# Float softmax: maximum subtracted before the turn, exponential after it, row sums from a column of ones

**Profiler page.** The page is one execution under the profiler, slowest core; times in us unless marked ns, Lnnn a source line. Parts: engine busy times, 40 slices in busy tenths (PEclk is TensorE's granted clock), DMA queues, the critical chain, the costliest instruction groups (busy, mean ns, idle before and its releaser), DMA issues.

```text
span 184.4 us, 3784 instructions; the slowest of 8 cores (181.0 to 184.4 us)
## 1 busy us (share of the span) xinstructions
PE 157.9 (86%) x1319; PEld 116.9 (63%) x1319; DVE 135.1 (73%) x428; ACT 116.8 (63%) x394; POOL 39.9 (22%) x66
## 2 busy tenths in 40 slices
PE   1599999999978736968877998999997999899994
PEld 1185676765636612754546995899665667569893
DVE  5368999689977969789797777664839669993300
ACT  0505898259713899956945991279569429996340
POOL 6211002130023143521602441110141220110400
PEclk9969999999999995597899999999999999999999
DMA  5849651619962429300000000000000000000000
GB/s 103 206 97 302 225 194 48 198 51 293 316 256 79 166 68 338 109 0 4 0 0 2 5 0 0 0 4 2 0 4 0 0 0 5 0 4 0 0 28 28
DMA packets 7306, 14.44 MB, mean 78 GB/s; under 512 B 1016, under 2 KB 5624, under 8 KB 6904
## 3 DMA queue, kind: packets, MB, share of 16 engines
q1 hardware_dynamic: 6704, 13.85, 24.2%
q10 hardware_dynamic: 584, 0.36, 0.9%
HBM read 13.95 MB, written 0.26 MB: 77 GB/s over the span
## 4 chain that ended last, share of the span: by engine, by line
PE 53%; ACT 24%; DVE 15%; issue 3%; DMA 2%; POOL 2%; DVEq 0%
ACT prob L938 9%; PE ps L631 8%; PE ps L818 8%; ACT prob L935 8%; PE ps L801 6%; PE ps L670 5%; PE ps L749 5%; PE ps L734 4%; PE ps L833 4%; PE ps L768 4%; PE ps L684 2%; DVE neg_max_raw L1165 2%; DMA ident<-in_ident 2%; DVE probT L1216 2%; POOL rstd L1340 2%
## 5 line engine op out<-in xcount | busy, mean ns | idle before, releaser
L938 ACT ACTIVATE prob<-ps,neg_max 128x128 f32<-128x128 f32 x128 | 35.0, 412 | 2.5 <-DVE neg_max L1176 1.3
L935 ACT ACTIVATE prob<-ps,neg_max,d_score 128x128 f32<-128x128 f32 x64 | 28.4, 485 | 5.8 <-DVE neg_max L1174 5.7
L1165 DVE TENSOR_REDUCE neg_max_raw<-ps 128x4 f32<-128x512 f32 x40 | 26.3, 680 | 2.1 <-PE ps L734 1.7
L818 PE MATMUL ps<-hT,w 128*128 128x128 f32 x192 | 22.5, 276 | 0.5 <-ACT hT L911 0.5
L818 PEld LDWEIGHTS ps<-hT,w 128*128 128x128 f32 x192 | 22.0, 192 | 1.2 <-ACT hT L911 1.1
L1340 POOL TENSOR_TENSOR rstd<-moments,power 128x1 f32<-128x1 f32 x14 | 7.8, 558 | 59.0 <-DVE moments L1073 59.0
L749 PE MATMUL ps<-ident,prob 128*128 128x128 f32 x128 | 19.1, 281 | 1.3 <-ACT prob L938 1.1
L631 PE MATMUL ps<-hT,weights 128*128 128x128 f32 x128 | 18.3, 289 | 1.4 <-DVE hT L1148 0.9
L631 PEld LDWEIGHTS ps<-hT,weights 128*128 128x128 f32 x128 | 16.3, 197 | 4.1 <-DVE hT L1148 1.6
L749 PEld LDWEIGHTS ps<-ident,prob 128*128 128x128 f32 x128 | 14.0, 141 | 5.6 <-ACT prob L938 3.6
L1361 POOL TENSOR_TENSOR prob<-prob,prob_scale 128x512 f32<-128x512 f32 x12 | 12.6, 1047 | 20.6 <-DVE prob_scale L1189 20.6
(11 more groups left out here) (134 smaller groups left out, 274.2 us busy)
## 6 DMA issues: line engine op xcount, KB each, us to landing
weights<-in_attention_weights SPq DMA_DIRECT2D x5, 768.0 KB, 9.0
w<-in_L_xattn_ff_w SPq DMA_DIRECT2D x1, 2048.0 KB, 12.4
w<-in_L_xattn_w SPq DMA_DIRECT2D x2, 1024.0 KB, 11.0
rvec<-in_row_constants SPq DMA_DIRECT2D x1, 1664.0 KB, 10.3
weights<-in_attention_weights SPq DMA_DIRECT2D x48, 32.0 KB
w<-in_L_xattn_ff_w SPq DMA_DIRECT2D x1, 1024.0 KB, 17.1
weights<-in_attention_weights SPq DMA_DIRECT2D x2, 256.0 KB, 7.5
prob<-in_ctx SPq DMA_DIRECT2D x2, 128.0 KB, 5.3
```

Source lines behind the costliest of these rows:

```text
L818: last = pe.matmul(dst[:, j * S:(j + 1) * S], w1[f.index][:, kt, c0:c0 + P], hT[b][:, kt, :], start=(kt == 0), stop=(kt == KT - 1))
L935: last = act.activation(prob[b][:, h, :], src, ACT.Exp, bias=bias, scale=d_score[:, i:i + 1], accum_out=sums[b][:, h:h + 1])
L938: last = act.activation(prob[b][:, h, :], src, ACT.Exp, bias=bias)
L1165: dve.tensor_reduce(dst[b][:, hs], heads_of(chunk_bank(b, c)), AX_X, ALU.max, negate=True).then_inc(done[b], 1)
```

**Old kernel.**

| what | value |
|---|---|
| time, median of 3 runs | 186.52 us (185.89 to 187.62) |
| the profiled execution: its own time | 186.32 us |
| its span, slowest core (all: 181.0 to 184.4) | 184.4 us |
| TensorE matmul busy | 157.9 us (86%) |
| VectorE busy | 135.1 us (73%) |
| ScalarE busy | 116.8 us (63%) |
| GpSimd busy | 39.9 us (22%) |
| chain of waits by engine | PE 53%, ACT 24%, DVE 15%, issue 3%, DMA 2%, POOL 2% |

**Computes.**

```python
# attention 0; 4 and 5 are alike (4 without a mask, 5 with the causal one)
scores = jnp.einsum('bhqd,bhkd->bhqk', Q, K) * scale
scores = jnp.where(context_mask[:, None, None, :], scores, -jnp.inf)
attn = jax.nn.softmax(scores, axis=-1)
attn = jnp.nan_to_num(attn, nan=0.0)
out = jnp.einsum('bhqk,bhkd->bhqd', attn, V)
# attention 1
m = jnp.max(scores, axis=-1, keepdims=True)
e = jnp.exp(scores - m) * mask.astype(scores.dtype)
probs = e / (jnp.sum(e, axis=-1, keepdims=True) + 1e-09)
attn = jnp.einsum('bhqk,bhkd->bhqd', probs, vh)
```

**Patch.** In all four float attentions the maximum is taken off first, the turn comes next, and one exponential of 128 x 512 goes from PSUM straight to probT. Chunks 0 and 2 are lowered by one VectorE instruction (`shift`), chunks 1 and 3 by four ScalarE instructions (`slide`). In attention 1 the mask's weights are multiplied in place on GpSimd (`tint`, chunks 0 to 2) and VectorE (`tone`, chunk 3). All four now use the padded values with a column of ones; the result is transposed in 32 x 32 blocks by VectorE out of PSUM (`back`), inverted, multiplied (`share`) and transposed again by VectorE (`attend`). Gone are `total`, `spread`, `spin`, `spin_keep`, `settle`, `lift` and `att_keep`. The scaling at the end of the quantised attentions moves from VectorE to ScalarE. The whole schedule is a new one, with the fourteen unread products in it again; of it only the lines with the first feed-forward's Gelu are shown.

```diff
-        self.summed = not self.quantised and not self.weighted
+
+    def slid(self, c):
+        return not self.quantised and c in SLID
...
-    stages = ("mask1 mask3 mask0 mask2 score0 score1 max0 clamp0 exp0 max1 clamp1 exp1 flip0 max2 clamp2 evac0 exp2 "
-              "flip1 max3 clamp3 values0 evac1 exp3 flip2 values1 evac2 flip3 values2 evac3 values3").split()
-    left_out = {None: ["mask0", "mask1", "mask2", "mask3", "clamp0", "clamp1", "clamp2", "clamp3"], "batch": ["mask1", "mask2", "mask3"]}.get(p.mask, [])
-    stages = [stage for stage in stages if stage not in left_out]
-    if p.summed:
-        stages = [stage.replace("evac", "first") for stage in stages]
-        for c in range(NC):
-            stages.insert(stages.index("exp%d" % c) + 1, "total%d" % c)
-    return stages
+    stages = ("mask1 mask3 mask0 mask2 score0 score1 max0 shift0 max1 clamp1 slide1 flip0 max2 shift2 exp0 flip1 max3 clamp3 slide3 tint0 values0 exp1 tint1 "
+              "flip2 values1 exp2 flip3 tint2 values2 exp3 scale3 values3").split()
+    left_out = {None: ["mask0", "mask1", "mask2", "mask3", "clamp1", "clamp3"], "batch": ["mask1", "mask2", "mask3"]}.get(p.mask, [])
+    if not p.weighted:
+        left_out = left_out + ["tint0", "tint1", "tint2", "scale3"]
+    return [stage.replace("scale3", "tone3") for stage in stages if stage not in left_out]
...
 def settling(p):
 
     guard = ["denom"] if p.guard else []
-    if p.summed:
-        return [step + half for half in "01" for step in guard + ["inv_denom", "spread", "spin", "spin_keep", "settle"]]
-    return [step + half for half in "01" for step in ["lift", "back"] + guard + ["inv_denom", "share"]] + ["attend", "att_keep"]
+    return [step + half for half in "01" for step in ["back"] + guard + ["inv_denom", "share", "attend"]]
...
-1invert1 1scale0 1weigh0 1invert2 0up0 1clamp3 1round0 1scale1 1weigh1 0gelu0 0up1 0gelu1 1round1 0mix0 1scale2 0mix1
...
-1gelu0 1up1 1mix0 1gelu1 1mix1 1down0 1mix2 0total0 1mix3 0exp3 1down1 0total1 0total2 0total3 0flip0 1ff_sum 0flip1
...
+0k 1max3 1clamp2 1exp2 1invert1 1scale0 0gate0 0bias 0v_keep 1weigh0 0k_keep0 0k_keep1 1clamp3 0gate1 0up0 1exp3
+1scale1 0up1 0gelu0 1invert2 1round0 1weigh1 1scale2 1weigh2 1round1 1invert3 1round2 1flip0 1flip1 1press3 0mix0
+0mix1 0gelu1 1flip2 1round3 1evac0 0mix2 0down0 0mix3 1evac1 1flip3 1evac2 0down1 1values0 1evac3 0ff_sum 1values1
...
+0score1 1v_keep 1gate0 1gate1 0max0 1gelu0 0max1 1up0 0max2 0max3 1mix0 0shift0 1gelu1 1up1 1mix1 1mix2 0slide1
...
-                elif a.kv == "ctx" and ATTENTIONS[a.index - 1].summed:
-
-                    pe.wait_ge(inv_kept[b], HALVES * (SUMMED.index(a.index - 1) + 1))
+                elif a.kv == "ctx" and a.index - 1 in FLOAT:
+
+                    pe.wait_ge(exp_done[b], NC * (a.index - 1) + 2)
...
+                if a.kv == "ctx" and a.index - 1 in FLOAT:
+                    pe.wait_ge(exp_done[b], NC * a.index)
...
+                    pe.wait_ge(slid_down[b], SLIDDEN.index((a.index, c)) + 1)
                 else:
-                    pe.wait_ge(exp_done[b], NC * a.index + c + 1)
+                    pe.wait_ge(shifted[b], SHIFTED.index((a.index, c)) + 1)
...
             def values(t, c, b):
                 a = PASSES[t]
-                if a.taken_by_act(c):
-                    pe.wait_ge(probT_by_act[b], taken_before(a, c, True) + 1)
+                if a.quantised:
+                    pe.wait_ge(probT_taken[b], NC * QUANTISED.index(a.index) + c + 1)
+                elif not a.weighted:
+                    pe.wait_ge(exp_done[b], NC * a.index + c + 1)
+                elif c in WEIGHED_LATE:
+                    pe.wait_ge(toned[b], WEIGHED_LATE.index(c) + 1)
                 else:
-                    pe.wait_ge(probT_by_dve[b], taken_before(a, c, False) + 1)
+                    pe.wait_ge(tinted[b], c + 1)
                 if c == 0:
                     pe.wait_ge(v_ready[b], a.index + 1)
                 for slot in range(c * CH, (c + 1) * CH):
                     h = head_at(slot)
                     j = slot % CH
-                    if a.weighted:
+                    if not a.quantised:
                         last = pe.matmul(pv(b, c // 2)[j * STRIP:(j + 1) * STRIP, c % 2 * S:(c % 2 + 1) * S],
                                          v_float[b][:, h, :], probT[b][:, slot, :], start=True, stop=True)
                     else:
                         half, m = c // HC, c % HC
-                        last = pe.matmul(attT_out(a, b, half)[j * STRIP:(j + 1) * STRIP, :], v_pairs_of(a, b)[:, half, j, m * STRIP:(m + 1) * STRIP],
-                                         (probT_q if a.quantised else probT)[b][:, slot, :], start=(m == 0), stop=(m == HC - 1))
+                        last = pe.matmul(attT_out(b, half)[j * STRIP:(j + 1) * STRIP, :], v_pairs_of(a, b)[:, half, j, m * STRIP:(m + 1) * STRIP],
+                                         probT_q[b][:, slot, :], start=(m == 0), stop=(m == HC - 1))
                 last.then_inc(pv_done[b], 1)
...
@@ -926,39 +893,38 @@
             def score(t, c, b):
 
                 a = PASSES[t]
-                act.wait_ge(max_ready[b], NC * a.index + c + 1)
+                if not a.quantised:
+                    act.wait_ge(prob_tp[b], NC * a.index + c + 1)
+                    act.activation(probT[b][:, heads_slice(c), :], heads_of(chunk_bank(b, c)), ACT.Exp).then_inc(exp_done[b], 1)
+                    return
...
-            def evac(t, c, b):
-
-                a = PASSES[t]
-                act.wait_ge(prob_tp[b], NC * a.index + c + 1)
-                act.activation(probT[b][:, heads_slice(c), :], heads_of(chunk_bank(b, c)), ACT.Identity).then_inc(probT_by_act[b], 1)
-
...
-            def lift(t, half, b):
-
-                a = PASSES[t]
-                act.wait_ge(pv_done[b], NC * a.index + (half + 1) * NC // HALVES)
-                act.activation(heads_out[b][:, half, :], pv(b, half), ACT.Identity).then_inc(lifted[b], 1)
-
-            def attend(t, c, b):
-                a = PASSES[t]
-                act.wait_ge(att_tp[b], 1)
-                act.activation(attT[b][:, :, :].rearrange("p t s -> p (t s)"), turned(b), ACT.Identity).then_inc(att_evac[b], 1)
+            def average(t, c, b):
+                a = PASSES[t]
+                i = QUANTISED.index(a.index)
+                act.wait_ge(pv_done[b], NC * (a.index + 1))
+                act.activation(attT[b][:, :, :].rearrange("p t s -> p (t s)"), bank(b, 0)[:, 0:D], ACT.Identity, scale=d_out[:, i:i + 1]).then_inc(att_evac[b], 1)
+
+            def slide(t, c, b):
+
+                a = PASSES[t]
+                if a.mask:
+                    act.wait_ge(max_ready[b], CLAMPED.index((a.index, c)) + 1)
+                    bias = neg_max[b]
+                else:
+                    act.wait_ge(max_found[b], NC * a.index + c + 1)
+                    bias = neg_max_raw[b]
+                for j in range(CH):
+                    h = c * CH + j
+                    last = act.activation(prob[b][:, h, :], chunk_bank(b, c)[:, j * S:(j + 1) * S], ACT.Identity, bias=bias[:, h:h + 1])
+                last.then_inc(slid_down[b], 1)
...
                 dve.wait_ge(v_mm[b], a.index + 1)
-                if a.index == 0:
-                    dve.wait_ge(pairs_cleared[b], 1)
                 if a.bv and a.index == 1:
                     dve.wait_ge(rows_loaded, 16)
-                if a.summed:
-                    for m in range(HC):
-                        dst, src = v_of_member(a, b, m), heads_of_member(v_out(b), m)
-                        last = dve.tensor_tensor(dst, src, heads_of_member(row(a.bv), m), ALU.add) if a.bv else dve.tensor_copy(dst, src)
-                    last.then_inc(v_ready[b], 1)
-                    return
+                if a.index:
+                    dve.wait_ge(pv_done[b], NC * a.index)
                 dst, src = v_float[b][:, :, 0:DH], v_out(b).rearrange("p (h e) -> p h e", e=DH)
-                dve.tensor_tensor(dst, src, row(a.bv).rearrange("p (h e) -> p h e", e=DH), ALU.add).then_inc(v_ready[b], 1)
+                if a.bv:
+                    dve.tensor_tensor(dst, src, row(a.bv).rearrange("p (h e) -> p h e", e=DH), ALU.add).then_inc(v_ready[b], 1)
+                else:
+                    dve.tensor_copy(dst, src).then_inc(v_ready[b], 1)
...
+            def shift(t, c, b):
+
+                a = PASSES[t]
+                dve.wait_ge(max_found[b], NC * a.index + c + 1)
+                dve.scalar_tensor_tensor(out=prob[b][:, heads_slice(c), :], in0=neg_max_raw[b][:, heads_slice(c)].unsqueeze(2).broadcast_to([P, CH, S]),
+                                         scalar=MAX_FLOOR if a.mask else NO_FLOOR, in1=heads_of(chunk_bank(b, c)),
+                                         op0=ALU.min, op1=ALU.add).then_inc(shifted[b], 1)
+
+            def tone(t, c, b):
+
+                a = PASSES[t]
+                dve.wait_ge(exp_done[b], NC * a.index + c + 1)
```

(78 more changed lines are left out.)

187 lines of the change are left out of this document (71 added, 116 removed).

**After the run.** Run time went up by 1.9%.

The changed kernel is slower. It took 190.39 us (median of its executions, 189.60 to 190.40 in the undisturbed ones) against 186.97 us, a ratio of 1.0189 with a 95% interval of 1.0111 to 1.0266. Measured again later, it took 190.03 us against 187.60 us: 1.0119 (1.0088 to 1.0149). The ratios are part of the measurement and need not be the quotient of the two medians. Executions in which the cores of one die ran disturbed are left out of every comparison; one kernel of the experiments had a single other execution left and so has no interval.

A forecast was written before the change was run, and what follows sets the result against it. The prediction took float attentions to wait on TensorE and ScalarE's exponentials in turn. It summed 186.5 - 8.0 + 2.7 - 1.7 - 1.3 + 4.4 + 0.5 = 183.1 us and predicted 183.0 us, range 178.0 to 188.5.

The forecast's parts named there:

- If the chain keeps its shape, that takes about 8.0 us off it.: Float attentions: halving ScalarE's exponentials, which hold 15.9 us of the chain of waits, takes about 8.0 us off it.
- The shifts (2.7 us): Float attentions, chunks 0 and 2: sixteen VectorE shifts at 0.68 us, four of them on the chain, add 2.7 us.
- the endings (4.4 us): Float attentions: division starts only after the last product; each ending some 1.1 us longer, four of eight exposed, adding 4.4 us.
- VectorE's total, forecast as level: Whole kernel: VectorE's total stays about level, since 15.5 us of sums go and shifts and transposes come.
- The 0.5 us forecast for GpSimd's pass: Attention 1: a GpSimd pass between exponential and values adds about 0.5 us exposed.
- Fewer turns on TensorE, 1.7 us saved: TensorE loses 24 turns; a quarter of some 7 us counted as saved, 1.7 us.
- The table loads, 1.3 us saved: Gelu and exponentials change places less often, saving two table loads; one, 1.28 us, stands on the chain.
- The other side: Float attentions wait for VectorE; half of the 8.0 us gained, all eight endings show: 191.5 us; slower by over 1%: 0.22.

**Why the prediction was wrong.**

The forecast was 183.0 us, faster. The kernel took 190.39 us, 1.9% more than before, outside the range of 178.0 to 188.5 us.

**The main cause.** The end of attention 1 now hangs on VectorE alone, TensorE stands idle there, and its clock falls to the lower level (1.2 GHz) for the projections of attention 2; with that, what attentions 4 and 5 gain (1.2 us) does not cover what is lost. TensorE worked 4.76 of 6 us at that place before and 2.04 us after, it waited 2.51 us for VectorE before the output projection of chain 1 where it had waited 0.26 us, and the granted clock in the next 6 us fell from 1.00 to 0.58 on the slowest core. Eight unread products in the idle gaps, with nothing else changed, brought the kernel from 1.0119 to 1.0024 of the kernel before, its interval reaching 0.9999. These two ratios are from two chips; on one chip, the products together with two fills of a buffer with zeros, moved to the start on GpSimd, gave 188.63 us for 190.03 us, 1.4 us less. The fills moved alone gave 1.0070, on the other chip, and shifted no milestone of their own stage. In one execution of the changed kernel the five cores whose projections fell into the half clock took 34.9 to 35.0 us from the end of attention 1 to that of attention 2, the other three 32.9 to 33.0 us; half of these 2.0 us came back in the next stretch, and 1.0 us was left.

The link to the idle stretch has its limits. Between 50 and 64 us no core of the kernel before had a half clock. In the changed kernel eight and six of eight had, with the products two, with the old ending of attention 1 alone (by way of ScalarE and TensorE) three, of which one over the projections; but with its old front too (exponential before the turn, the mask's weights multiplied in on VectorE) six of eight, though TensorE worked 4.0 to 4.7 of 6 us. The Trainium skill says in "TensorE: Matmul & The Clock Gate", What's actually happening, that the clock is throttled by default and that activity releases it. The products bear that out; a core at 0.72 beside one at 1.00 behind the same idle in one execution shows that idle time alone does not settle whether the clock falls.

**What the half clock does not explain.** Attention 1 itself lost 1.4 us (21.4 to 22.9 us in chain 1), as much as the products gave back, and why is open: neither its old front (1.0 us worse) nor its old ending (0.3 us better) nor both (1.8 us worse) gave it back, and with the old order of its steps besides it took 22.9 us, as in the changed kernel. Attention 0 lost another 0.1 to 0.6 us, by which kernels with the same attention 0 differ among themselves. And in the profile of the changed kernel the slowest core ran the last feed-forward at a clock of 0.81, which took 2.0 us of the 4.1 us by which its span grew; the profile of the kernel before has no such stretch. How much of the measured 3.4 us is of that kind is open.

**"If the chain keeps its shape, that takes about 8.0 us off it."** This is the step that failed first. The exponentials did leave: ScalarE went from 24% to 3% of the chain of waits, and its head-by-head instructions in the float attentions from 35.0 to 18.3 us of busy time, much as forecast. But the chain did not keep its shape. VectorE's share went from 15% to 30%. The maxima, of the same number and length in both kernels (0.68 us), had been beside it and now hold 6% of it (`neg_max_raw`, 1.8% before), and the endings came on top. In attentions 4 and 5, where nothing else disturbs, the whole new form brought 1.2 us in chain 1, from 38.0 to 36.8 us. A saving is worth the gap to the engine that is next, and VectorE had been the busier of the two in the whole kernel (135.1 against 116.8 us).

**The shifts (2.7 us) and the endings (4.4 us).** The prices of single instructions were right: 0.68 us for the shift as forecast, 0.43 us for the transpose out of PSUM (0.45), 0.31 and 0.30 us for the shorter ones (0.28). VectorE's total, forecast as level, rose from 135.1 to 139.5 us. What the sum left out was that these instructions of one engine stand in a line with the maxima, and that GpSimd can hold them up. In attention 1 a clamp took 1.03 us for 0.16 us while GpSimd worked. The Trainium skill, "SBUF — State Buffer", SBUF: two separate sides, calls the pair of ports that the two engines share "an exclusive lock, not a bandwidth split"; the rows agree in kind. That it made attention 1 slow is not shown: with the GpSimd passes gone and the old front back attention 1 was 1.0 us longer. The 0.5 us forecast for GpSimd's pass was not measured by itself.

**Fewer turns on TensorE, 1.7 us saved.** Nothing shows this saving, and at the end of attention 1 it went the other way. Of the 24 turns, six on each chain had filled that place, and with the old ending, which has them, TensorE worked 4.09 of the 6 us for 2.04, and attention 2 took 33.0 us for 34.9. Time off an engine counts as a gain only where the engine is what is waited for, and on TensorE it can cost the clock.

**The table loads, 1.3 us saved.** Two of six went, as forecast; in chain 1 the stretch with the first of them, from attention 2 to feed-forward 0, took 41.8 us before and after. Their 1.3 us show nowhere.

**The other side.** The rival named half of the mechanism: VectorE becomes what float attentions wait for, and the endings show, for 191.5 us. It was closer than the forecast, in part by luck, since it had no clock in it either, and the stated range ended 3.0 us below it.

**What to carry to other kernels.**

Before work is moved off an engine, look up which engine is next in the same stretch, and cost the move by the gap between the two and not by what is taken away; a serial ending moved to the busiest engine stands in line with all that the engine does there. Look for what a change makes TensorE wait for: an idle end of a stage can be paid again in the next stage's matmuls, at half clock, and some unread products in the gap tell within one run how much of a loss is of that kind. An instruction that stands on the chain of waits, even at five times its length, need not be worth anything: here a normalisation on VectorE went from 1.90 to 0.35 us, and the end of its stage moved by no more than it differs between kernels without that edit (34.4 to 34.9 us).

**What the runs showed of the hardware.**

Two things were not expected. First, the half clock is not the same for all cores of one execution: behind the same idle stretch of TensorE two cores of eight kept the upper level, one lost it early and paid 0.6 us in attention 1, and five lost it for the projections, for 2.0 us each at the end of attention 2 and 1.0 us at the end of feed-forward 0. Second, there is a third granted clock. In the last feed-forward the cores ran at 0.81 or at 1.00. Core 2 and core 1 of the changed kernel, by windows:

```profile
174.00:180.00 6.00, 6.00 (x36) 5.46 (x35) 0.83 (x2) 1.19 (x5) 0.72 (x1) 0.81 0.06 22
180.00:186.00 6.00, 5.91 (x29) 4.88 (x28) 0.05 (x1) 1.90 (x7) 0.00 (x0) 0.81 0.00 0
```

```profile
174.00:180.00 6.00, 6.00 (x44) 5.64 (x43) 0.83 (x2) 2.06 (x7) 0.73 (x1) 1.00 0.06 22
180.00:186.00 6.00, 3.98 (x21) 3.22 (x20) 0.42 (x1) 1.14 (x4) 0.00 (x0) 1.00 0.06 22
```

The stretch took 14.1 to 14.5 us with it and 12.5 us without. It came on cores 2, 3, 6 and 7 in the first profile, on 2 and 3 in the second, on 0 to 3, 6 and 7 with the old ending of attention 1, and on none in the profile of the kernel before. In these it lasted 12 to 16 us. In the kernels measured on another chip it lasted 4 to 5 us and cost 0.2 to 0.9 us, and on a third chip it did not come at this place. No profile shows that the change brings it: it differs between chips and between executions of one kernel. "TensorE: Matmul & The Clock Gate" of the Trainium skill, Seeing it yourself, names a clock of 13/16, which is 81.2%, as a limit on peak current that takes the whole die. The 0.81 in the rows agrees; that it takes the whole die does not hold here, since in the first profile two cores of each die ran at 0.81 and the other two at 1.00.
